# A fused attention and feed-forward block: the last unit and the end reordered, the first unit and its fills reordered

## What was changed

The head: ScalarE writes the first bfloat16 part straight from PSUM, VectorE makes the second and third, GpSimd only multiplies by cos and makes the low parts of the rotated values. The first plain fills of `stack` go in two halves, by pairs of heads (12 transfers of half the size, six on SyncE and six on ScalarE, and later 12 more on SyncE, six of them after the send of a rotated half and before the rotated fills). The first unit begins with 16 denominators instead of 6 and waits only for the first 12 transfers at its start.

The end: the last unit begins with a numerator chunk and no denominator, takes denominators of the upper query half first, and has five tiles of the end (normalisation of the upper half, its two output projections, its two transposes) inside its steps 37 to 49. After the unit, 18 tiles go through six banks in one list that alternates the upper half's feed-forward with the lower half's normalisation, projection, layernorm and feed-forward. Each output pair is sent once its own shared part is added; only if an expert is routed to is it sent again.

```diff
...
+ORDER_FIRST = [16, (0,), 1, (1,), 1, (2,), 1, (3,), 1, (4,), 12]
+ORDER_LAST = [0, (0,), 4, (1,), 0, (2,), 7, (3,), 11, (4,), 10]
...
+STEPS = [unit_steps(ORDER, [("den", j, i) for j in range(HG) for i in range(NB)])] * G
+STEPS.append(unit_steps(ORDER_LAST, [("den", j, i) for half in (1, 0) for j in range(HG)
+                                     for i in range(half * NB // 2, (half + 1) * NB // 2)]))
+STEPS.append(unit_steps(ORDER_FIRST, [("den", j, i) for j in range(HG) for i in range(NB)]))
...
+    (6, 9, 20, 21, 25, 29, 30, 31, 35, 44, 46, 48),
+    (21, 23, 26, 28, 31, 33, 35, 38, 40, 42, 45, 47),
...
+    {0: ("ffn", 4), 3: ("ffn", 5), 8: ("ffn", 6), 17: ("ffn", 7), 37: ("end", 0), 38: ("end", 1),
+     40: ("end", 2), 47: ("end", 3), 49: ("end", 4)},
+    {0: ("qk", 0), 4: ("v", 0), 8: ("turn", 1), 10: ("v", 1), 14: ("qk", 2), 18: ("v", 2), 22: ("turn", 3), 24: ("v", 3)},
...
-LAST_TILES = [("route", 0), ("ffn", 0), ("ffn", 1), ("route", 1), ("ffn", 2), ("ffn", 3), ("route", 2),
-              ("ffn", 4), ("ffn", 5), ("ffn", 6), ("ffn", 7)]
+END_TILES = [("norm", 0), ("acc", 2), ("acc", 3), ("t2", 2), ("t2", 3), ("norm", 1), ("up", 2),
+             ("logits_t", 1), ("acc", 0), ("acc", 1), ("up", 3), ("down", 2), ("t2", 0), ("t2", 1),
+             ("logits", 1), ("down", 3), ("logits_t", 0), ("up", 0), ("up", 1), ("logits", 0), ("down", 0),
+             ("down", 1), ("routed", 0)]
+IN_LOOP = sum(kind == "end" for kind, _ in SIDE[G].values())
+RECIPROCALS_LAST = (5, 35)
+BRANCH_LAST = 28
...
+        def first_fill(engine, a, term, heads, stacked):
+
+            part = (Q_TERMS, K_TERMS)[a][term]
+            src = scratch[0].rearrange("c s (d h) t -> c s d (h t)", h=HG)
+            cols = slice(heads * HG // 2 * C, (heads + 1) * HG // 2 * C)
+            engine.dma_start(stack[term:ROWS:TERMS, 0, 0, a, cols], src[part, a][:, cols]).then_inc(stacked, 16)
...
-                        send_out(b - 1, pair)
-
-            def send_out(b, g):
-                sp.wait_ge(out_ready, at(b, G, g + 1))
+                        send_out(b - 1, pair, pair)
+
+            def send_out(b, g, n):
+                sp.wait_ge(out_ready, at(b, G, n + 1))
                 sp.sem_inc(held["sp"], 1)
-                sp.wait_ge(taken["gen"], at1(b, TILES["gen"], TILES["gen"]))
-                sp.sem_inc(held["sp"], 1)
+                if b < B - 1:
+                    sp.wait_ge(taken["gen"], at1(b, TILES["gen"], TILES["gen"]))
                 sp.dma_start(out_v[b][:, 2 * g:2 * g + 2, :], x_mid[:, 2 * g:2 * g + 2, :]).then_inc(out_sent, 16)
...
-            for term, part in enumerate(Q_TERMS):
-                sp.dma_start(stack[term:ROWS:TERMS, 0, 0, 0, :], src[part, 0]).then_inc(plain_stacked[0], 16)
+            for term in range(TERMS):
+                first_fill(sp, 0, term, 0, first_stacked)
+            for term in range(TERMS):
+                first_fill(sp, 0, term, 1, plain_stacked[0])
             sp.wait_ge(low_ready, 4)
             first_parts(1, 1, rot_sent)
+            for term in range(TERMS):
+                first_fill(sp, 1, term, 1, plain_stacked[0])
             fill_stacks(0, 0, 1, rot_sent, rot_stacked)
...
-            for g in range(G):
-                send_out(B - 1, g)
+            for n, pair in enumerate((2, 3, 0, 1)):
+                send_out(B - 1, pair, n)
             sp.wait_ge(out_sent, at1(B, 16 * G, 0))
...
-            for n in range(4):
-                half = n % 2
-                if n < 2:
-                    pool.wait_ge(raw_ready, half + 1)
-                    nc.gpsimd.tensor_tensor(rot_of[half], raw_of[half], cos_sb[:, half * HALF:(half + 1) * HALF], ALU.mult)
-                pool.wait_ge(middle_ready, n + 1)
+            pool.wait_ge(raw_ready, 2)
+            pool.wait_ge(low_ready, 2)
+            for half in range(2):
+                nc.gpsimd.tensor_tensor(rot_of[half], raw_of[half], cos_sb[:, half * HALF:(half + 1) * HALF], ALU.mult
+                                        ).then_inc(first_product, 1)
+            for half in range(2):
+                pool.wait_ge(middle_ready, half + 3)
...
                 act.wait_ge(full["qk"], half + 1)
+                nc.scalar.activation(parts[:, half, 0, :], bank(4 + half), ACT.Copy).then_inc(first_ready, 1)
+            for half in range(2):
+                act.wait_ge(taken["qk"], half + 1)
                 nc.scalar.activation(raw_of[half], bank(4 + half), ACT.Copy).then_inc(raw_ready, 1)
             for half in range(2):
                 act.wait_ge(first_sent[half], 16)
-            src = scratch[0].rearrange("c s (d h) t -> c s d (h t)", h=HG)
-            for term, part in enumerate(K_TERMS):
-                act.dma_start(stack[term:ROWS:TERMS, 0, 0, 1, :], src[part, 1]).then_inc(plain_stacked[0], 16)
+            for term in range(TERMS):
+                first_fill(act, 1, term, 0, first_stacked)
...
+            for n in range(IN_LOOP, len(END_TILES)):
+                pe.wait_ge(end_taken, n - 2 * RING + 1)
+                end_tile(n, bank(n))
...
+            def high_reciprocals(b, g):
+
+                dve.wait_ge(exp_done, at(b, G * NSTEP, g * NSTEP + LAST_HIGH_DEN + 1))
+                nc.vector.reciprocal(rden[:, NB // 2:NB, g % 2, :], den[:, g % 2, NB // 2:NB, :])
...
+            def end_tile(n, side):
+
+                what, t = END_TILES[n]
+                b = B - 1
+                if what == "norm":
+                    spread_reciprocals((t,))
+                if what == "routed":
+                    route(b)
+                dve.wait_ge(end_full, n + 1)
+                if what == "norm":
+                    y = y_sb[:, 1, (1 - t) * HALF:(2 - t) * HALF]
+                    nc.vector.tensor_tensor(y, side, y, ALU.mult).then_inc(end_taken, 1)
+                elif what == "acc":
+                    if t == 2:
+                        dve.wait_ge(out_sent, at1(b, 16 * G, 0))
+                    blocks = slice(2 * t, 2 * t + 2)
+                    nc.vector.tensor_tensor(x_mid[:, blocks, :], side.rearrange("p (i d) -> p i d", i=2), x_acc[:, blocks, :],
+                                            ALU.add).then_inc(end_taken, 1)
+                    settle()
+                    block_stats(x_mid, t)
+                    if t % 2 == 1:
+                        layernorm_stats(1, 2 * t - 2, 2 * t + 2)
+                        for t0 in (t - 1, t):
+                            layernorm(x_mid, 1, t0, xn2_ready)
+                elif what == "t2":
+                    nc.vector.tensor_copy(xn2t[:, :, 2 * t * P:(2 * t + 2) * P], side.rearrange("p (k n) -> p k n", k=KC)
...
+                elif what == "down":
+                    y = x_mid[:, 2 * t:2 * t + 2, :]
+                    nc.vector.tensor_tensor(y, side.rearrange("p (i d) -> p i d", i=2), y, ALU.add).then_inc(end_taken, 1)
+                    dve.drain().then_inc(out_ready, 1)
...
+                        if unit_of(b, g) == G and s == RECIPROCALS_LAST[1]:
+                            high_reciprocals(b, g)
...
-                dve.wait_ge(raw_ready, half + 1)
-                first_split(half, raw_of[half])
+                dve.wait_ge(first_ready, half + 1)
+                nc.vector.tensor_tensor(rest_of[half], bank(4 + half), parts[:, half, 0, :], ALU.subtract).then_inc(taken["qk"], 1)
+                settle()
+                nc.vector.tensor_copy(parts[:, half, 1, :], rest_of[half]).then_inc(middle_ready, 1)
+                settle()
+                nc.vector.tensor_tensor(parts[:, half, 2, :], rest_of[half], parts[:, half, 1, :], ALU.subtract
+                                        ).then_inc(low_ready, 1)
+            dve.wait_ge(raw_ready, 2)
...
-            reciprocals(last_b, G - 1)
-            spread_reciprocals()
-            for t in range(2):
-                norm_tile(last_b, 1, t, bank(t))
-            for t in range(4):
-                acc_tile(last_b, 1, t, bank(2 + t))
-            layernorm_stats(1)
-            for t in range(2):
-                layernorm(x_mid, 1, t, xn2_ready)
-            for t in range(4):
-                t2_tile(last_b, t, bank(t))
-            for n, (kind, t) in enumerate(LAST_TILES):
-                if (kind, t) == ("route", 2):
-                    route(last_b)
-                (route_tile if kind == "route" else ffn_tile)(last_b, t, bank(n % 4))
+            low_reciprocals(last_b, G - 1)
+            for n in range(IN_LOOP, len(END_TILES)):
+                end_tile(n, bank(n))
...
```

More of the change, by code:

```diff
@@ L61, with unit_steps @@
 ORDER = [6, (0,), 1, (1,), 7, (2,), 5, (3,), 5, (4,), 8]
-def unit_steps():
-    steps, dens = [], [("den", j, i) for j in range(HG) for i in range(NB)]
-    for item in ORDER:
+ORDER_FIRST = [16, (0,), 1, (1,), 1, (2,), 1, (3,), 1, (4,), 12]
+ORDER_LAST = [0, (0,), 4, (1,), 0, (2,), 7, (3,), 11, (4,), 10]
+def unit_steps(order, dens):
+    steps, dens = [], list(dens)
+    for item in order:
         if isinstance(item, tuple):
@@ L71, in unit_steps, with unit_of @@
```

(135 more changed lines are left out.)

75 lines of the change are left out of this document (43 added, 32 removed).

## What the kernel has to compute

```python
xn = layernorm(x); q, k, v = split(xn @ Wqkv)          # 16 heads of 16
num = exp(rope(q) @ rope(k).T * scale)
den = exp(q @ k.T * scale).sum(-1, keepdims=True)
y = where(causal, num / den, 0) @ v
x = x + y @ Wout + bout
xn = layernorm(x)
shared = square(relu(xn @ Ws1)) @ Ws2
logits = xn @ Wr; top2 -> prob = trunc(softmax(top2) one-hot)
x = x + shared + sum_e prob[:, e] * expert_e(xn)
```

## Baseline

| | us |
|---|---|
| median of 3 runs (lowest, highest) | 1724.95 (1722.38, 1730.55) |
| profiled execution, its own time | 1729.71 |
| its span in the trace | 1728.1 |
| ScalarE busy (share of span) | 1594.2 (92%) |
| TensorE matmul busy | 1517.6 (88%) |
| VectorE busy | 852.2 (49%) |
| GpSimd busy | 515.5 (30%) |
| mean granted TensorE clock | 0.96 |

### One profiled run, no edit

One profiled execution on the slowest core, in us unless ns is written; L12 is line 12 of the kernel. 1 busy time (PEld: TensorE's weight loads), 2 busy tenths in 40 slices (PEclk: granted clock), 3 DMA queues, 4 the chain that ended last, 5 costly groups with the idle time before them and its releaser, 6 DMA issues.

```text
span 1728.1 us, 25467 instructions
## 1 busy us (share of the span) xinstructions
PE 1517.6 (88%) x8224; PEld 588.5 (34%) x8224; DVE 852.2 (49%) x1946; ACT 1594.2 (92%) x2639; POOL 515.5 (30%) x865
## 2 busy tenths in 40 slices
PE   2988989899899989899898898999998999989985
PEld 1322323333333333333333333333333333333324
DVE  4434434754446554555446654456545554455215
ACT  1899999999999999999999999999999999999990
POOL 3223232422333232232333313332233323223110
PEclk8988999999999999999999999999999999999896
DMA  5332233331434314333333313343043332432200
GB/s 155 110 113 86 83 110 110 112 105 46 135 104 123 111 46 138 105 109 92 99 125 122 98 65 126 101 134 110 24 138 107 120 101 68 132 119 65 83 25 25
DMA packets 95005, 172.05 MB, mean 100 GB/s; under 512 B 15504, under 2 KB 82064, under 8 KB 82576
## 3 DMA queue, kind: packets, MB, share of 16 engines
q1 hardware_dynamic: 94272, 169.15, 31.5%
q10 hardware_dynamic: 592, 1.18, 0.3%
HBM read 111.55 MB, written 58.72 MB: 99 GB/s over the span
## 4 chain that ended last, share of the span: by engine, by line
ACT 66%; PE 15%; DVE 11%; issue 4%; DVEq 1%; POOL 1%; DMA 1%; SPq 0%; POOLq 0%
ACT scores L488 44%; ACT probs L498 19%; PE scores L544 4%; ACT probs L500 3%; PE side L602 3%; PE scores L551 3%; DVE rest L852 2%; PE y_ps L573 2%; DVE parts L850 2%; DVEq L789 1%; DVE raw L865 1%; DVE parts L856 1%; PE side L657 1%; DVE turned L870 1%; DVE rot L874 1%
## 5 line engine op out<-in xcount | busy, mean ns | idle before, releaser
L488 ACT ACTIVATE scores<-scores 128x1024 f32<-128x1024 f32 x1024 | 1051.5, 1041 | 37.8 <-PE scores L544 36.9
L544 PE MATMUL scores<-stack 96*128 96x512 bf16 x2048 | 591.4, 388 | 80.8 <-ACT scores L488 36.7
L498 ACT ACTIVATE probs<-scores 128x1024 f32<-128x1024 f32 x512 | 487.2, 1037 | 33.2 <-PE scores L551 32.6
L551 PE MATMUL scores<-stack 96*128 96x512 bf16 (+3 forms) x1536 | 337.1, 337 | 51.9 <-ACT scores L488 37.6
L394 POOL TENSOR_SCALAR_AFFINE_SELECT probs<-probs 128x256 f32<-128x256 f32 (+1 forms) x640 | 231.8, 387 | 426.4 <-ACT probs L498 304.8
L573 PE MATMUL y_ps<-probs,v_sb 128*32 128x512 f32 (+3 forms) x3072 | 332.8, 505 | 8.8 <-POOL probs L394 7.6
L544 PEld LDWEIGHTS scores<-stack 96*128 96x128 bf16 x2048 | 151.2, 98 | 514.1 <-ACT scores L488 236.3
L404 POOL TENSOR_TENSOR parts<-rest,parts 128x512 bf16<-128x512 f32 x124 | 143.2, 1154 | 314.7 <-DVE parts L856 314.7
L551 PEld LDWEIGHTS scores<-stack 96*128 96x128 bf16 x1536 | 124.4, 99 | 289.3 <-ACT scores L488 118.1
L488 ACT ACTIVATION_READ_ACCUMULATOR scores<-scores 128x1 f32 x1024 | 219.6, 214 | 0.0
L402 POOL TENSOR_TENSOR rot<-raw,cos_sb 128x512 f32<-128x512 f32 x62 | 89.4, 1442 | 398.1 <-DVEq L866 398.1
(11 more groups left out here) (121 smaller groups left out, 1082.8 us busy)
## 6 DMA issues: line engine op xcount, KB each, us to landing
stack<-qk_parts SPq DMA_DIRECT2D x762, 128.0 KB, 2.6
qk_parts<-parts SPq DMA_DIRECT2D x127, 384.0 KB, 2.6
out<-x_mid SPq DMA_DIRECT2D x32, 256.0 KB, 2.8
x_in<-in_L_attn_x SPq DMA_DIRECT2D x7, 1024.0 KB, 5.4
x_in<-in_L_attn_x SPq DMA_DIRECT2D x2, 512.0 KB, 4.4
stack<-qk_parts ACTq DMA_DIRECT2D x6, 128.0 KB, 4.6
probs<-in_L_attn_Wqkv SPq DMA_DIRECT2D x1, 512.0 KB, 5.7
cos_sb<-in_cos SPq DMA_DIRECT2D x1, 512.0 KB, 6.5
```

The source lines that it names most:

```text
L488: nc.scalar.activation(src, src, ACT.Exp, scale=SCALE, accum_out=den[:, g % 2, i, j:j + 1]).then_inc(exp_done, 1)
L498: nc.scalar.activation(probs[:, chunk % 2, j, :], src, ACT.Exp, scale=SCALE).then_inc(exp_done, 1)
L544: mm = nc.tensor.matmul(tile[:, half * HALF:(half + 1) * HALF], q[:, j, i * P:(i + 1) * P], k[:, j, half * HALF:(half + 1) * HALF], start= ...
L551: mm = nc.tensor.matmul(tile[:, col:col + n], k[:, h, i * P:(i + 1) * P], q[:, h, q0:q0 + n], start=True, stop=True)
```

## A guess before measuring

ScalarE's exponentials were taken to bound the kernel between its two ends, so gains at both ends lie on the path. Head -8, tail -16 and last unit +1 sum to -23, giving 1702 us, range 1695 to 1711.

## Timing with the edit

Change in run time: -1.6%.

The changed kernel takes 1697.64 us (median of four runs, 1695.72 to 1699.53) against 1724.11 us; the ratio is 0.984 with a 95% interval of 0.9812 to 0.9868, so 26.5 us less. The profiled execution took 1698.21 us, with a span of 1696.6.

A forecast was written before the change was run, and what follows sets the result against it.

The forecast's parts named there:

- Head, -8: Before the first exponential and in the wait for rotated fills: 8 to 9 us gained, 1 us given back.
- the rotated values were to be ready some 2 us earlier: In the first unit's inputs: values ready 2 us earlier, but six more SyncE transfers ahead, so rotated fills hardly move.
- That the order is what makes the fills pay: In the first unit: 14 or 15 denominators done by 52.5 us instead of 6, so no wait for rotated fills.
- Tail, 45 to 28 or 29: After the last exponential: 11.5 us to the normalising, 11 for the rest, 5.5 for output; 16 us shorter.
- Last unit, +1: Inside the last unit: five tiles make TensorE wait for VectorE, the transposes above all, costing 1 us.
- the way to a slower kernel that the prediction named: First and last units: TensorE waits, drops to the low clock, delays ScalarE 0.3 us per step; 1732 us; slower chance 0.02.

## Review

### Why the prediction was nearly right, and which of its terms was wrong

The prediction was 1702 us, 1695 to 1711, from the sum -8 (head) -16 (tail) +1 (last unit) = -23. The kernel took 1697.64 us, 26.5 less than before (1724.11). The main cause: two stretches in which ScalarE had nothing to do became shorter. The tail after its last exponential went from 45.0 to 28.2 us, and the first unit gave 7.9 us.

**Head, -8: right in sum, its parts within 1 us but for one.** The prediction had the first plain parts at 25.4 us, their fills at 28, the first denominator at 35, 14 or 15 denominators done at 52.5 us and no wait for the rotated fills. The trace has 26.1, 28.7, 36.0, 14 and no wait. The parts came 0.7 us late because the second half's projection ended at 23.0 us instead of 22.5 and VectorE had a gap of 0.5 before its last step. The lead over the old kernel rose from 5.2 us at the first denominator to 9.9 by the unit's step 22 and fell to 7.9 at its end: 2.0 us came back, where 1 was forecast for numerator chunks that stand closer together. With the head changed alone the kernel took 1717.12 us against 1725.07, 8.0 less.

The part that missed: the rotated values were to be ready some 2 us earlier. They were ready at 37.0 us instead of 37.2. That six more transfers stand ahead of the rotated fills cost nothing either. SyncE issued them from 37.48 to 41.15 us, a time in which the old kernel's SyncE issued nothing (37.6 to 42.0), and the rotated fills started at 41.27 instead of 42.02. The last of them landed at 50.9 instead of 51.4 us, so the conclusion, that they hardly move, held.

The start of 5.2 us has two sources in the rows. The split ends 2.5 us earlier (26.06 against 28.54), and from the issue of the first fills to the first matmul it takes 6.3 us instead of 9.0, with half the bytes. In the old kernel VectorE's subtraction took 1.59 us at 21.92 while GpSimd multiplied from 21.54 to 22.97, and the same subtraction took 0.69 at 30.48 with GpSimd idle:

```profile
21.54 1.43 POOL L460 TENSOR_TENSOR rot<-raw,cos_sb 128x512 f32<-128x512 f32 x1 [9.98 <-ACT raw L513]
21.92 1.59 DVE L1084 TENSOR_TENSOR rest<-raw,parts 128x512 f32<-128x512 f32 x1
...
30.48 0.69 DVE L1084 TENSOR_TENSOR rest<-rot,parts 128x512 f32<-128x512 f32 x1
```

In the new kernel the first subtractions take 0.69, with GpSimd waiting (they also read one input from PSUM). The Trainium skill's page "SBUF — State Buffer", section "Who interferes with whom", says that a VectorE instruction with two inputs in SBUF contends with a GpSimd instruction that reads SBUF, over a port pair that they share; the trace agrees, also where the new kernel still overlaps them (an addition at 28.13 us took 1.59 beside a GpSimd product from 27.46 to 29.17).

**That the order is what makes the fills pay: right.** The prediction said that the rotated fills hardly move, so that earlier first fills need more denominators to work on. With the new fills and the old 6 denominators, ScalarE did the six by 43.2 us and waited 8.06 us; unit 1 started 1.4 us earlier than before, and the kernel took 1706.72 us, 18.4 less than the kernel before beside it. With 16 denominators and the old first split and fills unit 1 started 2.0 us earlier, and it took 1702.82, 24.4 less than the kernel before beside it. At unit 1 the two give 1.4 and 2.0 us alone and 7.9 together. The whole times agree for the first (8.1 of 26.5 us lost) and less for the second (2.1 lost), with medians of the kernel before up to 3 us apart.

**Tail, 45 to 28 or 29: right in sum, its three parts off.** Forecast were 11.5 us to the normalising, 11 to the last addition and 5.5 for the output. Measured were 12.7, 12.1 and 3.5. TensorE's granted clock is 0.78 there (0.66 in the old tail). The views by windows of the kernel before, of the changed one, and of the changed one with the five tiles of the upper query half put after the last unit, in that order (columns: stretch, its length, busy us and count of TensorE matmul, weight load, VectorE, ScalarE and GpSimd, granted clock, DMA share, GB/s):

```profile
1684.00:1728.00 44.00, 25.52 (x92) 18.71 (x92) 23.85 (x78) 0.21 (x1) 0.00 (x0) 0.66 0.07 24
```

```profile
1669.00:1696.00 27.00, 18.08 (x74) 12.22 (x74) 17.57 (x61) 0.21 (x1) 0.00 (x0) 0.78 0.12 39
```

```profile
1669.00:1712.00 43.00, 25.93 (x94) 17.73 (x94) 26.62 (x92) 0.21 (x1) 0.00 (x0) 0.70 0.07 25
```

VectorE is busy for 54%, 65% and 62% of these tails: none is bound by one engine, each is a chain in which VectorE and TensorE hand over to each other. So moving the five tiles into the last unit took off their full length and not their busy time: with them after the unit VectorE is busy 9.1 us more (26.62 against 17.57), and the tail is 43.6 us, 15.4 more (some of it perhaps for the lower clock, 0.70 against 0.78). Of the output the prediction saved too little: it counted the issue of the four transfers, and not that each half's transfers start while the other half is still being computed. With the sends behind the routed branch again the tail was 33.0 us, 4.8 more, in the one execution taken. The new list costs some 3.4 us by itself (16.8 against 15.4 + 4.8) if the two add up, probably for its second chain of small layernorm instructions (2.9 us); this last is argued, not shown. The early sends are worth this only where no expert is routed to, as here.

**Last unit, +1: wrong, its sign too.** The step was "five tiles inside the last unit make TensorE wait for VectorE, the transposes above all: +1". The unit took 50.0 us instead of 51.3. ScalarE was idle once in it, 0.67 us, well before the tiles, whose first is at step 37; in the old last unit it was idle three times (0.51, 0.72 and 0.19 us). With the tiles after the unit it took 51.4. Windows of the end of the last unit, changed kernel first, then the one with the tiles after it (columns as above), and ScalarE's row with idle time in the latter:

```profile
1658.00:1669.00 11.00, 7.66 (x52) 2.54 (x50) 7.57 (x28) 10.49 (x21) 0.99 (x3) 1.00 0.00 0
```

```profile
1657.00:1669.00 12.00, 9.76 (x41) 1.85 (x40) 1.13 (x3) 10.31 (x20) 0.77 (x2) 0.64 0.01 1
```

```profile
1665.29 1.01 ACT L540 ACTIVATE scores<-scores 128x1024 f32<-128x1024 f32 x1 [1.12 <-PE scores L598]
```

The tiles stood in slack: TensorE was busy for 7.7 of 11 us at a granted clock of 1.00, and the one idle time of 1.12 us belongs to the kernel without them, where the clock averaged 0.64, so part of that stretch ran at 1.2 GHz. It fell at 1655.2 us, after 15.2 us in which TensorE had been busy for 12.1 (13.2 in the changed kernel at the same place). Why it fell there is not tested. Over the whole last unit the granted clock was 0.87 in the old kernel and 0.97 in the changed one, over the first unit 0.91 and 0.97. So the way to a slower kernel that the prediction named, TensorE at the low clock in these two units (1732 us), did not come; the clock there rose instead.

Of the 3.5 us that the sum missed, the last unit is 2.3 and the tail 0.8. The rest is within the spread of the runs. One term may be missing: unit 30, the last but one, took 54.4 us in the two traces with the old end and 52.5 or 52.6 in the six with the new one, at a granted clock of 0.94 against 1.00. No order of work in it changed, so those 1.9 us may be the change's or chance. The changes of head and end alone gave 8.0 and 21.3 us, 29.2 in sum by the medians against 26.5 for both; whether they add up is open: the spread allows it.

### What to carry to other kernels

At the ends of a pipelined kernel, price a piece of work by the length of its chain and not by its busy time, and move it into a stretch where the main engine is busy anyway: five small tiles with 9.1 us of VectorE work took 15.4 us off the tail, and the unit that took them in showed no wait for them. An earlier first input is only worth something if there is enough work that needs that input alone; count how many steps fit before the next input lands. Compare a trace step by step against that of a kernel with the same middle before you credit the middle's gain to the change.

### What was not expected of the hardware

Two executions of the same head, in the changed kernel and in the one with the head alone changed, differ before the change acts. The eight matmuls of the first projection started at 17.0 us in both and took 5.96 us in one and 3.67 in the other, while the granted clock reads 1.00 in both. So VectorE's first subtraction started at 21.44 us and at 19.60, and the first denominator followed at 36.04 and 33.81. Why is open. And the middle of an unchanged program varied: the kernel with the end alone changed ran units 0 to 30 6.6 us faster than the profiled execution of before, 2.2 of it in unit 1 (51.4 against 53.7 us for 50 steps), the rest after unit 23, mostly in units 26 and 30 (52.8 and 52.5 us against 54.2 and 54.4). The granted clock differed with it: 0.87 against 0.93 in unit 1, 0.94 against 1.00 in unit 30.
